# Two passes over an adjacency matrix on one core: the middle's per-node products taken out of the rounds, one more product per group in the second pass

## The chip, the cores and the metric

One core of a Trainium2 chip runs the whole program; its engines are TensorE (PE), VectorE (DVE), ScalarE (ACT), GpSimd (POOL) and SyncE (SP, which only issues transfers). The metric is the device time of one execution in microseconds (us). The kernel before takes 913.98 us, the median of three runs from 912.64 to 917.59.

## The reference

`adj` is 5120 x 5120 float32, `x` is 5120 x 64. What is computed, cut to what matters:

```python
e = concat(par_u0*par_u1*(diag_u*x[:2048] @ W_u) + x[:2048],
           par_i0*par_i1*(diag_i*x[2048:] @ W_i) + x[2048:])
h  = adj @ (adj.T @ e)                                   # the first pass
x1 = layernorm(x + layernorm(h)*gamma + beta + x)        # the middle, row by row
z  = x1 @ B.T
u  = tanh(concat(x1, t) @ W1 + b1) @ W2 + b2             # W1: 65 x 128, W2: 128 x 64
out = layernorm(x1 + u + adj @ z - rowsum(adj) * z)      # the second pass
```

## The kernel before, in words

**First pass.** `adj` is read in ten panels of 512 columns (J = 0 to 9), each in ten groups of 512 rows. SP loads a group's tile into `raw` (1 MB, five buffers). PE multiplies it by `E` (`mm_y`, L806), which gives the panel's part of `adj.T @ e`; and since `adj` times that needs the tile transposed, PE turns six of the ten groups (L791; ACT copies them to `AT`, L401), while DVE turns the other four from a second load in fourths of 32 partitions (`rawq`, issued by POOL in units of half a group, L263; `turn_vgroup`, L612). The next panel's loop multiplies them (`mm_h`, L835), and DVE adds the result to `hT`. Panel 0 is written out ahead of the loop: there `x` comes in four parts (L305), DVE scales it (L589), PE turns it (L762) and multiplies it by `W_u` or `W_i` (L773), DVE makes `E` of it (L598). DVE's program has `scale_x(1)`, which needs the second part of `x`, ahead of `make_e(0)`.

**Middle.** After the last panel comes a loop of rounds, a pipeline over ten groups of 512 nodes (`ROUNDS`): PE centres `h` (L881), ACT squares (L428, L434), DVE sums and scales (L693 to L712) with POOL's power between (L521), PE turns `x1` (L891), ACT copies it to `xT` (L417) and again, sorted, to `xS` (L419). PE then makes `Z` (L899) and the hidden layer (`w1`, L904), ACT its tanh (L446), PE the product with `w2c` (L912), and DVE adds that to `R` (L724). After the rounds PE makes `Zm`, which is `Z` with its rows in the order in which the second pass wants them, by 40 products of `xS` (L936), and ACT copies it (L457).

**Second pass.** `adj` is read again in pieces of 128 rows, each in four quarters of 1280 columns that land in 32 partitions each (`raw2`, five slots). Pieces 0 to 3 are issued by SP (quarters 0 and 1, partitions 0 to 63) and by ACT (quarters 2 and 3, partitions 64 to 127; L251), ACT's after its last round; from piece 4 on POOL issues all four, piece 4 only when PE has read `xS`, which lies in that slot. A group m is 256 rows, two pieces. DVE transposes it in blocks of 32 (L748), in four tiles h = 0 to 3, each in two halves c of a piece; the order is `TURNS`: (0,0), (1,0), (2,0), (0,1), (1,1), (2,1), (3,0), (3,1). There are three buffers for these tiles, so a tile's first half waits until PE has read the tile three before it. PE multiplies tile after tile by `Zm` into one sum (L967, 20 products a tile, two 64-column halves side by side), and after the second tile turns the group before (`turn_out`, L945). ACT and POOL finish the rows, SP stores them.

Of the kernel before, what the change touches and what calls it, by code (L numbers as in the profile page):

```python
# [25 lines left out]
ALU = mybir.AluOpType  # L26
# [3 lines left out]
P = 128  # L30
D = 64
# [26 lines left out]
LOAD_AT = {2: (4, 5), 5: (6, 7)}  # L58
# [9 lines left out]
ROUNDS = NG + 4  # L68
# [20 lines left out]
FIRST = 4  # L89
ZB = 8  # L90
# [12 lines left out]
BANK_X1T, BANK_HID, BANK_Z, BANK_U = 4, 5, 0, 1  # L103

BANK_ZM = 2
BANK_ACC = 6
BANK_OUT = 1


def build(nc, x, adj, W_u, diag_u, par_u, W_i, diag_i, par_i, ln_gamma, ln_beta, t, B, W1, b1, W2, b2, out):  # L110
    ctx = ExitStack()
    with ctx:
# [39 lines left out]
        hid = sb("hid", [P, G * P])  # L152
# [38 lines left out]

        xS = raw2[0:D, 0, :, :].rearrange("k b c -> k (b c)").rearrange("k (s q c) -> k s q c", q=Q, c=BLK)

        def slot_of(n):

            return (n + 1) % SLOTS
# [25 lines left out]
        x1_turned, xT_copied, z_mm, hid_mm, hid_made, u_mm = (  # L222
            sem(n) for n in ("x1_turned", "xT_copied", "z_mm", "hid_mm", "hid_made", "u_mm"))
        x1b_made, z_copied, r_ready = (sem(n) for n in ("x1b_made", "z_copied", "r_ready"))
        csums_made, cent_made, sel_made, ones_set = sem("csums_made"), sem("cent_made"), sem("sel_made"), sem("ones_set")
        xS_copied = sem("xS_copied")
        zm_mm, zm_copied = sem("zm_mm"), sem("zm_copied")
# [42 lines left out]
        def wait_slot(eng, n):  # L270

            if n >= SLOTS:
                m, c = divmod(n - SLOTS, PIECES)
                eng.wait_ge(tt_made, PIECES * TPG * m + TURNS.index((TPG - 1, c)) + 1)
            elif n == SLOTS - 1:
                eng.wait_ge(zm_mm, SETS // ZB)
            else:
                if n == 0:
                    eng.wait_ge(vt_made, HALVES * NV * NB)
                eng.wait_ge(p2_done, 2 * (NG * (NB - 1) + (2, 5, 9, 9)[n]))  # L280

        def set_runs(g):

            runs, b = [], 0
            while b < G * Q:
                q, j = divmod(g * G * Q + b, SETS)
                end = min(G * Q, b + SETS - j)
                runs.append((b, end, j, q))
                b = end
            return runs  # L290

        RUNS = [len(set_runs(g)) for g in range(NG)]
# [9 lines left out]
        def _(sp):  # L302
# [18 lines left out]
            def load_block(J, peeled):  # L321
                first_col = J * W if peeled else sp.snap(J * W)
                for g in range(NG):
                    if peeled and 1 <= g < len(X_PARTS):
                        load_x(g)
# [31 lines left out]
        def _(act):  # L357
# [55 lines left out]
            for i in range(ROUNDS):  # L413
                if 3 <= i < NG + 3:
# [3 lines left out]
                    for b0, b1, set0, q in set_runs(g):  # L418
                        act.copy(xS[:, set0:set0 + b1 - b0, q, :],  # L419
                                 ps[0:D, BANK_X1T, b0 * BLK:b1 * BLK].rearrange("k (j c) -> k j c", c=BLK)).then_inc(xS_copied, 1)  # L420
# [14 lines left out]
                if 3 <= i < NG + 3:  # L435
# [5 lines left out]
                    act.wait_ge(hid_mm, g + 1)  # L441
                    if g == 0:
                        act.wait_ge(hb_made, 1)
                    else:
                        act.wait_ge(u_mm, g)
                    act.activation(hid[:, :], ps[:, BANK_HID, :], ACT.Tanh, bias=hbias[:, 0:1]).then_inc(hid_made, 1)  # L446

# [7 lines left out]
            for b in range(SETS // ZB):  # L455
                act.wait_ge(zm_mm, b + 1)
                act.copy(Zm[:, b * ZB:(b + 1) * ZB, 0:D - 1],  # L457
                         ps[:, BANK_ZM + b % 2, :].rearrange("p (s d) -> p s d", d=D)[:, :, 0:D - 1]).then_inc(zm_copied, 1)

            def finish(m):  # L460
# [4 lines left out]
                for c in range(PIECES):  # L465
                    rows = slice(c * PROWS, (c + 1) * PROWS)
                    act.copy(accT[:, m % 2, rows].rearrange("p (i b e) -> p i b e", b=RB, e=SHARES),
                             acc(m)[:, rows].rearrange("p (b e i) -> p i b e", b=RB, e=SHARES)).then_inc(acc_copied, 1)
                act.wait_ge(o_turned, m + 1)
# [9 lines left out]

            for m in range(NG2):  # L480
                finish(m)
# [3 lines left out]
        def _(pool):  # L485
# [7 lines left out]
            for u in range(min(RQ, HALVES * NV)):  # L493
                load_unit(pool, 0, 0, u)
# [44 lines left out]
            def finish(m):  # L539
                tiles = slice(m * G2, (m + 1) * G2)  # L540
                wide = [P, G2, D]
                if m == 0:
                    pool.wait_ge(z_copied, NG)
                    pool.wait_ge(r_ready, NG)
# [23 lines left out]
            load_piece(FIRST)  # L568
            for m in range(NG2):
                for n in range(FIRST + 1 + PIECES * m, min(FIRST + 1 + PIECES * (m + 1), PIECES * NG2)):  # L570
                    load_piece(n)
# [4 lines left out]
        def _(dve):  # L576
# [61 lines left out]
            for g in range(NG - 1):  # L638
# [5 lines left out]
                for v in range(NV - 1):  # L644
                    if TURN_AT[VGROUPS[v]] == g:
# [39 lines left out]
            for i in range(ROUNDS):  # L685
# [33 lines left out]
                if i >= 4:  # L719
                    g = i - 4  # L720
                    dve.wait_ge(u_mm, g + 1)
                    dve.wait_ge(x1b_made, g + 1)
                    rg = R[:, g * G:(g + 1) * G, :]
                    dve.tensor_tensor(rg, rg, ps[:, BANK_U, 0:G * D].rearrange("p (t d) -> p t d", d=D),  # L724
                                      ALU.add).then_inc(r_ready, 1)
# [11 lines left out]

            dve.wait_ge(p2_done, 2 * NG * NB)
# [13 lines left out]
        def _(pe):  # L752
# [113 lines left out]
            pe.wait_ge(sel_made, 3)  # L866
# [18 lines left out]
            def turn_x1(g):  # L885
                pe.wait_ge(x1_ready, g + 1)
                if g:
                    pe.wait_ge(xT_copied, g)
                    pe.wait_ge(xS_copied, sum(RUNS[:g]))
# [4 lines left out]
            def mm_z(g):  # L894
# [7 lines left out]
                if g:  # L902
                    pe.wait_ge(hid_made, g)
                pe.matmul(ps[:, BANK_HID, :], w1[:, :], xT[:, g * G * P:(g + 1) * G * P],  # L904
# [92 lines left out]
```

## Time and profile before

| | us |
|---|---|
| median of three runs | 913.98 |
| the profiled execution | 912.9 |
| its span, first to last instruction | 911.2 |
| PE busy | 811.1 (89%) |
| DVE busy | 435.0 (48%) |
| POOL busy | 417.4 (46%) |
| ACT busy | 195.0 (21%) |

The execution's own time is 1.7 us more than its span. The page cuts the span into 40 slices of 22.8 us; the first pass fills the first 23 of them, the middle the next four, and the second pass the rest. "PE" counts matrix products, "PEld" the loading of their stationary operand. Each float32 product appears as two instructions in the trace, so a tile of the second pass is 20 of them. "clock" is the share of TensorE's full clock that was granted: 1.00 is 2.4 GHz and 0.50 is 1.2 GHz.

### The profile page before, as it was taken

The page shows a single profiled execution, that of the slowest core. Times are in us where ns is not written, and L with a number is a line of the kernel's source. Part 1 is how long each engine was busy: PE and PEld are TensorE (multiplying, and loading weights), DVE is VectorE, ACT ScalarE, POOL GpSimd, SP SyncE. Part 2 cuts the span into 40 slices and gives each one's busy share as a digit, 9 for nine tenths or more (in the row PEclk, how much of TensorE's full clock was granted, in tenths as well). Part 3 has the DMA queues.
Part 4 walks back from the last instruction along what each step waited for, and adds up shares of the span by engine and source line. Part 5 has one row for each costly group of instructions (what it writes and reads, how often), then busy time and mean ns, then how long its engine had stood idle before and what let it go on. Part 6 is the DMA issues. An engine that isn't in the chain of part 4 may idle for free.

```text
span 911.2 us, 16561 instructions
## 1 busy us (share of the span) xinstructions
PE 811.1 (89%) x6502; PEld 566.2 (62%) x6502; DVE 435.0 (48%) x497; ACT 195.0 (21%) x378; POOL 417.4 (46%) x646
## 2 busy tenths in 40 slices
PE   1889999999999999999999999996878787877875
PEld 1666677777677777777677667773545454545543
DVE  0233233333323333324233376257877777778782
ACT  1223223223232222223223234310010000101010
POOL 7545444443444452634444054223464645455432
PEclk9999999999999999999999999858888887979797
DMA  8999999999999999999999132168999999999970
GB/s 212 298 299 269 294 315 298 299 297 299 310 286 307 304 303 298 307 299 304 290 312 301 32 116 102 69 228 308 359 359 365 340 386 347 373 348 371 352 249 6
DMA packets 132087, 255.44 MB, mean 280 GB/s; under 512 B 50028, under 2 KB 50132, under 8 KB 132052
## 3 DMA queue, kind: packets, MB, share of 16 engines
q0 software_dynamic: 64768, 136.75, 47.8%
q1 hardware_dynamic: 65840, 112.91, 38.0%
q10 hardware_dynamic: 1444, 5.30, 1.6%
q8 instruction: 24, 0.39, 0.2%
q14 instruction: 11, 0.09, 0.0%
HBM read 253.21 MB, written 1.31 MB: 279 GB/s over the span
## 4 chain that ended last, share of the span: by engine, by line
PE 84%; DVE 7%; DMA 5%; ACT 1%; issue 1%; ACTq 1%; POOL 0%; SPq 0%; POOLq 0%; DVEq 0%
PE ps L967 23%; PE ps L806 20%; PE ps L835 19%; PE ps L791 12%; DVE tt L748 6%; DMA raw<-in_adj_dram 3%; PE ps L817 2%; DMA X<-in_x_dram 2%; PE ps L945 1%; PE ps L773 1%; PE ps L899 1%; PE ps L904 1%; PE ps L912 1%; PE ps L881 1%; ACTq L251 1%
## 5 line engine op out<-in xcount | busy, mean ns | idle before, releaser
L263 POOL DMA_DIRECT2D rawq<-in_adj_dram x320 | 225.9, 714 | 227.7 <-DVE VT L612 221.1
L967 PE MATMUL ps<-tt,Zm 128*64 128x256 f32 x1600 | 224.3, 446 | 62.5 <-DVE tt L748 61.6
L748 DVE STREAM_TRANSPOSE tt<-raw 128x1280 f32<-128x1280 f32 x160 | 230.9, 1487 | 77.9 <-PE ps L967 66.4
L967 PEld LDWEIGHTS ps<-tt,Zm 128*64 128x64 f32 x1600 | 141.4, 162 | 137.8 <-issue 89.8
L806 PE MATMUL ps<-raw,E 128*64 128x256 f32 x1600 | 191.9, 385 | 0.0
L401 ACT COPY AT<-ps 128x1024 f32<-128x1024 f32 x120 | 115.6, 1015 | 287.2 <-PE ps L835 286.8
L806 PEld LDWEIGHTS ps<-raw,E 128*64 128x64 f32 x1600 | 114.7, 139 | 58.4 <-issue 3.3
L619 DVE TENSOR_TENSOR hT<-hT,ps 128x512 f32<-128x512 f32 x60 | 41.2, 687 | 182.0 <-PE ps L835 182.0
L791 PE MATMUL ps<-ident,raw 128*128 128x128 f32 x960 | 117.9, 276 | 0.0
L791 PEld LDWEIGHTS ps<-ident,raw 128*128 128x128 f32 x960 | 103.7, 141 | 21.2 <-issue 20.8
L835 PE MATMUL ps<-AT,y 128*64 128x256 f32 x960 | 116.8, 385 | 0.0
L251 POOL DMA_DIRECT2D raw<-in_adj_dram x144 | 92.6, 650 | 33.0 <-PE ps L936 27.1
L612 DVE STREAM_TRANSPOSE VT<-rawq 128x1024 f32<-128x1024 f32 x80 | 94.5, 1219 | 0.0
L624 DVE TENSOR_TENSOR hT<-hT,ps 128x256 f32<-128x256 f32 x80 | 30.0, 417 | 117.2 <-PE ps L835 117.2
L835 PEld LDWEIGHTS ps<-AT,y 128*64 128x64 f32 x960 | 63.7, 137 | 35.6 <-issue 9.0
L835 PE MATMUL ps<-VT,y 128*64 128x256 f32 x640 | 76.1, 380 | 0.7 <-ACT y L385 0.7
L547 POOL TENSOR_TENSOR oz<-Z,ot 128x128 f32<-128x128 f32 x20 | 7.9, 397 | 131.7 <-ACT ot L472 131.7
L835 PEld LDWEIGHTS ps<-VT,y 128*64 128x64 f32 x640 | 45.7, 137 | 23.8 <-ACT y L385 0.8
L472 ACT COPY ot<-ps 128x130 f32<-128x130 f32 x20 | 5.3, 268 | 191.0 <-PE ps L945 191.0
L521 POOL TENSOR_TENSOR rstd<-sqsum,minus_half 128x4 f32<-128x4 f32 x20 | 20.0, 1014 | 20.0 <-DVE sqsum L679 20.0
L817 PEld LDWEIGHTS ps<-add_halves,yT 128*128 128x128 f32 x160 | 18.6, 192 | 5.5 <-ACT yT L379 5.1
L817 PE MATMUL ps<-add_halves,yT 128*128 128x64 f32 x160 | 20.0, 278 | 1.9 <-DVE out_sel L663 1.9
(85 smaller groups left out, 384.1 us busy)
## 6 DMA issues: line engine op xcount, KB each, us to landing
raw<-in_adj_dram SPq DMA_DIRECT2D x100, 1024.0 KB, 7.4
raw<-in_adj_dram POOLq DMA_DIRECT2D x144, 640.0 KB, 10.8
rawq<-in_adj_dram POOLq DMA_DIRECT2D x320, 128.0 KB, 5.6
raw<-in_adj_dram SPq DMA_DIRECT2D x8, 640.0 KB
raw<-in_adj_dram ACTq DMA_DIRECT2D x8, 640.0 KB
out_dram<-X SPq DMA_DIRECT2D x20, 64.0 KB, 4.4
X<-in_x_dram SPq DMA_DIRECT2D x1, 512.0 KB, 9.7
X<-in_x_dram SPq DMA_DIRECT2D x1, 384.0 KB, 17.4
```

The costliest lines, as they stand in the source:

```text
L251: eng.dma_start(raw2[q * BLK:(q + 1) * BLK, slot_of(n), :, :], src).then_inc(landed, 16)
L263: eng.dma_start(rawq[q * BLK:(q + 1) * BLK, slot, :, :], src).then_inc(rawq_in[slot], 16)
L401: act.copy(AT[:, PGROUPS.index(g), 2 * u:2 * u + 2, :], ps[:, b0:b0 + 2, :]).then_inc(at_ready, 1)
L612: dve.transpose(VT[:, v, :, rows].rearrange("p j (b r) -> p j b r", r=BLK), blocks).then_inc(vt_made, 1)
L619: dve.tensor_tensor(cols, cols, ps[:, BANK_P2 + g % 2, :], ALU.add).then_inc(h_added, 1)
L624: ins = dve.tensor_tensor(cols, cols, sums_h, ALU.add)
L748: dve.transpose(tt[:, v % TBUF, :, rows].rearrange("p j (b r) -> p j b r", r=BLK), blocks).then_inc(tt_made, 1)
L791: ins = pe.transpose(ps[:, BANK_T + k, r * P:(r + 1) * P], raw[:, g % RAW, r, k * P:(k + 1) * P], ident[:, :])
L806: ins = pe.matmul(ps[half * D:(half + 1) * D, BANK_YT + c, 0:WC], E[:, i, :], raw[:, g % RAW, r + half, c * WC:(c + 1) * WC], start=(i < 2 ...
L817: ins = pe.matmul(ps[:, BANK_Y, (v * CH + k) * D:(v * CH + k + 1) * D], yT[:, v, k * P:(k + 1) * P], add_halves[:, :], start=True, stop=True)
L835: ins = pe.matmul(ps[half:half + D, BANK_P2 + g % 2, c * HN:(c + 1) * HN], y[:, v, k, :], src[:, i, k, c * HN:(c + 1) * HN], start=(k < 2) ...
L967: ins = pe.matmul(acc(m)[half:half + D, :], Zm[:, k, :], tt[:, v % TBUF, i, :], start=(k < 2), stop=(k >= SETS - 2))
```

## The change

It does three things. In panel 0 the second part of `x` is loaded ahead of the first tile, and the fourths of the panel are issued two units at a time after POOL's groups 0, 2, 4 and 6 instead of four units at the very start. In the middle, the hidden layer, its tanh, the product with `w2c` and its addition leave the rounds, and so do the sorted copies `xS` and the 40 products for `Zm`: `Zm` is now filled by 16 copies of `Z` from one block of 32 partitions to another, 14 on ACT inside the rounds and two on DVE behind them; with that a fifth piece is loaded before the pass by SP and ACT. In the second pass each group has a product for the hidden layer at its start (`mm_hid`), two tanh instructions on ACT (`make_hid`), and one more product into the group's sum after the third tile (`add_u`), with `w2z`, a copy of `w2c` with a last column of zeros.

```diff
-LOAD_AT = {2: (4, 5), 5: (6, 7)}
+LOAD_AT = {0: (0, 1), 2: (2, 3), 4: (4, 5), 6: (6, 7)}
+TURN_FIRST = (3, 5, 7)
-ROUNDS = NG + 4
+ROUNDS = NG + 3
-FIRST = 4
+FIRST = 5
...
+        def sort_z(copy, q, b):
+            return copy(Zm[q * BLK:(q + 1) * BLK, b:SETS:Q, 0:D - 1], Z[b * BLK:(b + 1) * BLK, q * TPQ:(q + 1) * TPQ, 0:D - 1])
...
# SP, ahead of panel 0
+            load_x(1)
             load_block(0, True)
...
# ACT, in a round
-                    for b0, b1, set0, q in set_runs(g):
-                        act.copy(xS[...], ps[0:D, BANK_X1T, ...]).then_inc(xS_copied, 1)
...
-                    act.activation(hid[:, :], ps[:, BANK_HID, :], ACT.Tanh, bias=hbias[:, 0:1]).then_inc(hid_made, 1)
+                    for q in range(Q):
+                        if ((q + 1) * TPQ - 1) // G == g:
+                            act.wait_ge(z_copied, g + 1)
+                            for b in range(Q if q < Q - 1 else Q // 2):
+                                sort_z(act.copy, q, b).then_inc(zm_act, 1)
...
# POOL, ahead of panel 0
-            for u in range(min(RQ, HALVES * NV)):
-                load_unit(pool, 0, 0, u)
...
# DVE, in a round
-                    dve.wait_ge(u_mm, g + 1)
-                    dve.tensor_tensor(rg, rg, ps[:, BANK_U, 0:G * D]..., ALU.add).then_inc(r_ready, 1)
...
# DVE, after panel 0 and after the rounds
+            dve.wait_ge(cent_made, 3)
+            dve.tensor_copy(w2z[:, 0:D - 1], w2c[:, 0:D - 1]).then_inc(sel_made, 1)
+            dve.memset(w2z[:, D - 1:D], 0.0).then_inc(sel_made, 1)
...
+            dve.wait_ge(z_copied, NG)
+            for b in range(Q // 2, Q):
+                sort_z(dve.tensor_copy, Q - 1, b).then_inc(zm_dve, 1)
...
# PE, second pass
+            def mm_hid(m):
+                if m:
+                    pe.wait_ge(hid_made, PIECES * m)
+                pe.matmul(ps[:, BANK_HID, 0:ROWS2], w1[:, :], xT[:, m * ROWS2:(m + 1) * ROWS2],
+                          start=True, stop=True).then_inc(hid_mm, 1)
+            def add_u(m):
+                pe.wait_ge(hid_made, PIECES * (m + 1))
+                pe.matmul(acc(m)[0:D, :], w2z[:, :], hid[:, m % 2, :], start=False, stop=False).then_inc(hid_read, 1)
...
             for m in range(NG2):
+                mm_hid(m)
...
+                    if t == 2:
+                        add_u(m)
```

On PE, in the middle of the rounds of the kernel before: one round from the turn of `x1` on, with its place in the next one. `hT` holds `xT`, `w` is `w1`.

```order
L891 MATMUL ps<-ident,x 64x128 x4
L881 MATMUL ps<-centre,hT 128x128 x4
L912 MATMUL ps<-w2c,hid 128x64 x4
L835 MATMUL ps<-VT,y 64x256 x8
L899 MATMUL ps<-BTc,hT 128x64 x4
L904 MATMUL ps<-hT,w 128x512
```

The same round on PE in the changed kernel, and after the last round its first group of the second pass:

```order
L883 MATMUL ps<-ident,x 64x128 x4
L874 MATMUL ps<-centre,hT 128x128 x4
L828 MATMUL ps<-VT,y 64x256 x8
L891 MATMUL ps<-BTc,hT 128x64 x4
...
L898 MATMUL ps<-hT,w 128x256
L944 MATMUL ps<-tt,Zm 64x256 x30
L904 MATMUL ps<-hid,w2z 64x256
L944 MATMUL ps<-tt,Zm 64x256 x10
```

Of the six steps the hidden layer's two are gone, and one product now leads each group and one stands ahead of its fourth tile.

On ACT, the rounds' last steps and what follows, of the kernel before (`raw` is `xS`):

```order
L417 COPY hT<-ps 64x512
L419 COPY raw<-ps 64x16x32
L440 COPY Z<-ps 128x256
L446 ACTIVATE hid<-ps,hbias 128x512
L251 DMA raw<-in_adj_dram 32x4x1280 x8
L457 COPY Zm<-ps 128x8x63 x5
L467 COPY accT<-ps 128x128 x2
```

And of the changed kernel:

```order
L408 COPY hT<-ps 64x512
L428 COPY Z<-ps 128x256
L282 COPY Zm<-Z 32x10x63 x2
L249 DMA raw<-in_adj_dram 32x4x1280 x10
L450 ACTIVATE hid<-ps,hbias 128x4x32 x2
L461 COPY accT<-ps 128x128 x2
L450 ACTIVATE hid<-ps,hbias 128x4x32 x2
```

The transfers of ACT now stand behind the sorting copies and are ten instead of eight; the tanh has moved behind them.

On POOL, at the very start, of the kernel before:

```order
L492 MEMSET minus_half 128x4
L263 DMA rawq<-in_adj_dram 32x8x128 x16
L495 MEMSET hT 128x4096
L500 TENSOR_TENSOR X<-X 128x256
L502 TENSOR_TENSOR X<-X,bet 128x256
```

And of the changed kernel:

```order
L489 MEMSET minus_half 128x4
L490 MEMSET hT 128x4096
L495 TENSOR_TENSOR X<-X 128x256
L497 TENSOR_TENSOR X<-X,bet 128x256
L261 DMA rawq<-in_adj_dram 32x8x128 x8
```

The first fourths are issued after the first group of `E` is made, half as many at a time.

## Rows read from the trace of the kernel before

**Rows 1.** The page's 40 slices of 22.8 us: GB/s moved.

```profile
GB/s 212 298 299 269 294 315 298 299 297 299 310 286 307 304 303 298 307 299 304 290 312 301 32 116 102 69 228 308 359 359 365 340 386 347 373 348 371 352 249 6
```

**Rows 2.** Waits after 600 us: who waited for whom, total us, times, longest.

```profile
DVE tt L748 <- PE ps L967: 66.4, 58, 5.2
PE ps L967 <- DVE tt L748: 61.6, 19, 5.3
...
DVE tt L748 <- DMA raw<-in_adj_dram: 4.6, 2, 2.4
```

**Rows 3.** Chain that ended last, in the second pass: start us, us, what.

```profile
638.06 6.22 PE ps L967 x40
644.88 4.52 PE ps L967 x40
649.42 2.92 DVE tt L748 x2
652.47 6.09 PE ps L967 x40
...
666.74 7.47 PE ps L967 x40
...
682.40 6.22 PE ps L967 x40
```

**Rows 4.** Stretches of the pass: length, busy PE, PEld, DVE, ACT, POOL, clock, DMA, GB/s.

```profile
638.60:642.00 3.40, 3.40 (x20) 2.38 (x18) 2.10 (x2) 0.00 (x0) 1.04 (x2) 0.50 0.99 339
...
665.90:672.70 6.80, 5.96 (x28) 3.75 (x30) 4.86 (x4) 0.00 (x0) 2.32 (x4) 0.50 1.02 385
```

**Rows 5.** Timeline of the start, PE: start us, us, engine line op, count, idle before.

```profile
10.22 1.97 PE L773 MATMUL ps<-wu,hT 64*128 64x64 f32 x8 [0.67 <-ACT hT L371]
...
21.11 1.06 PE L762 MATMUL ps<-ident,hT 128*64 128x128 f32 x4 [8.93 <-DVE hT L589]
...
24.74 3.35 PE L806 MATMUL ps<-raw,E 128*64 128x256 f32 x16
```

**Rows 6.** Timeline of the rounds, DVE and PE.

```profile
536.07 0.42 DVE L693 SCALAR_TENSOR_TENSOR a<-ps,rstd 128x256 f32<-128x256 f32 x1 [0.80 <-POOL rstd L521]
...
540.04 1.06 PE L881 MATMUL ps<-centre,hT 128*128 128x128 f32 x8
540.14 0.42 DVE L693 SCALAR_TENSOR_TENSOR a<-ps,rstd 128x256 f32<-128x256 f32 x1 [0.80 <-POOL rstd L521]
...
546.15 1.06 PE L881 MATMUL ps<-centre,hT 128*128 128x128 f32 x8
...
571.87 0.42 DVE L693 SCALAR_TENSOR_TENSOR a<-ps,rstd 128x256 f32<-128x256 f32 x1 [0.45 <-POOL rstd L521]
...
576.38 0.42 DVE L707 SCALAR_TENSOR_TENSOR x<-a,rstd 128x256 f32<-128x256 f32 x1 [1.13 <-POOL rstd L521]
```

**Rows 7.** Groups by line, 524 to 585 us: busy us, mean ns, idle before.

```profile
L904 PE MATMUL ps<-hT,w 64*128 64x512 f32 x20 | 10.7, 617 | 0.0
L912 PE MATMUL ps<-w2c,hid 128*128 128x64 f32 x73 | 9.8, 276 | 1.4 <-ACT hid L446 1.4
...
L417 ACT COPY hT<-ps 64x512 f32<-64x512 f32 x10 | 5.7, 567 | 0.1
```

**Rows 8.** Timeline from the rounds' end into the pass.

```profile
584.16 9.13 ACTq L251 DMA_DIRECT2D raw<-in_adj_dram  x8
...
593.76 4.30 DVE L748 STREAM_TRANSPOSE tt<-raw 128x1280 f32<-128x1280 f32 x3 [6.50 <-DMA raw<-in_adj_dram]
...
600.46 4.30 DVE L748 STREAM_TRANSPOSE tt<-raw 128x1280 f32<-128x1280 f32 x3 [2.40 <-DMA raw<-in_adj_dram]
...
605.33 11.78 PE L967 MATMUL ps<-tt,Zm 128*64 128x256 f32 x80 [0.87 <-ACT Zm L457]
...
620.88 4.30 DVE L748 STREAM_TRANSPOSE tt<-raw 128x1280 f32<-128x1280 f32 x3 [2.19 <-DMA raw<-in_adj_dram]
```

**Rows 9.** A stretch while only ACT's transfers run, columns as in Rows 4.

```profile
590.00:600.00 10.00, 9.87 (x47) 9.68 (x47) 4.30 (x3) 1.69 (x3) 0.00 (x0) 0.50 0.51 210
```

More of the change, by code:

```diff
@@ L150, in build @@
         y = sb("y", [P, 2, CH, D])
-        hid = sb("hid", [P, G * P])
+        hid = sb("hid", [P, 2, ROWS2])
+        w2z = sb("w2z", [H, D])
         accT = sb("accT", [P, 2, ROWS2])
@@ L279, in wait_slot @@
                     eng.wait_ge(vt_made, HALVES * NV * NB)
[L280 to L292, printed above, removed]
+                    eng.wait_ge(p1_done, 2 * NG * NB)
+                eng.wait_ge(p2_done, 2 * (NG * (NB - 1) + (0, 2, 5, 9, 9)[n]))
+        def sort_z(copy, q, b):
+            return copy(Zm[q * BLK:(q + 1) * BLK, b:SETS:Q, 0:D - 1], Z[b * BLK:(b + 1) * BLK, q * TPQ:(q + 1) * TPQ, 0:D - 1])
         def acc(m):
@@ L323, in load_block @@
                 for g in range(NG):
-                    if peeled and 1 <= g < len(X_PARTS):
-                        load_x(g)
+                    if peeled and 1 <= g < len(X_PARTS) - 1:
+                        load_x(g + 1)
                     if peeled and g == NG // 2:
@@ L454, in _, with make_hid @@
                 load_piece(n)
[L455 to L458, printed above, removed]
+            def make_hid(m):
+                act.wait_ge(hid_mm, m + 1)
+                if m == 0:
+                    act.wait_ge(hb_made, 1)
+                if m >= 2:
+                    act.wait_ge(hid_read, m - 1)
+                for c in range(PIECES):
+                    rows = slice(c * PROWS, (c + 1) * PROWS)
+                    act.activation(hid[:, m % 2, rows].rearrange("p (b e i) -> p i b e", b=RB, e=SHARES),
+                                   ps[:, BANK_HID, rows].rearrange("p (i b e) -> p i b e", b=RB, e=SHARES),
+                                   ACT.Tanh, bias=hbias[:, 0:1]).then_inc(hid_made, 1)
             def finish(m):
@@ L565, in load_piece @@
                     load_quarter(pool, n, q, raw2_pool[slot_of(n)])
-            load_piece(FIRST)
             for m in range(NG2):
-                for n in range(FIRST + 1 + PIECES * m, min(FIRST + 1 + PIECES * (m + 1), PIECES * NG2)):
+                for n in range(FIRST + PIECES * m, min(FIRST + PIECES * (m + 1), PIECES * NG2)):
                     load_piece(n)
@@ L865, in _ @@
             pe.wait_ge(cent_made, 3)
-            pe.wait_ge(sel_made, 3)
+            pe.wait_ge(sel_made, 5)
             with pe.Fori(1, NB) as J:
@@ L901, in mm_z @@
                 ins.then_inc(z_mm, 1)
-                if g:
-                    pe.wait_ge(hid_made, g)
-                pe.matmul(ps[:, BANK_HID, :], w1[:, :], xT[:, g * G * P:(g + 1) * G * P],
+            def mm_hid(m):
+                if m:
+                    pe.wait_ge(hid_made, PIECES * m)
+                pe.matmul(ps[:, BANK_HID, 0:ROWS2], w1[:, :], xT[:, m * ROWS2:(m + 1) * ROWS2],
                           start=True, stop=True).then_inc(hid_mm, 1)
-            def mm_u(g):
-                pe.wait_ge(hid_made, g + 1)
-                if g:
-                    pe.wait_ge(r_ready, g)
-                for r in range(G):
-                    ins = pe.matmul(ps[:, BANK_U, r * D:(r + 1) * D], hid[:, r * P:(r + 1) * P], w2c[:, :],
-                                    start=True, stop=True)
-                ins.then_inc(u_mm, 1)
+            def add_u(m):
+                pe.wait_ge(hid_made, PIECES * (m + 1))
+                pe.matmul(acc(m)[0:D, :], w2z[:, :], hid[:, m % 2, :], start=False, stop=False).then_inc(hid_read, 1)
             mm_h(NB, 0)
@@ L928, in _ @@
                     mm_z(i - 3)
-            def make_zm(b):
-                if b >= 2:
-                    pe.wait_ge(zm_copied, b - 1)
-                for i in range(ZB):
-                    ins = pe.matmul(ps[:, BANK_ZM + b % 2, i * D:(i + 1) * D],
-                                    xS[:, b * ZB + i, :, :].rearrange("k q c -> k (q c)"), BTc[:, :], start=True, stop=True)
-                ins.then_inc(zm_mm, 1)
             def turn_out(m):
@@ L947, in turn_out @@
                 ins.then_inc(o_turned, 1)
-            pe.wait_ge(xS_copied, sum(RUNS))
             pe.wait_ge(h_scaled, NG)
             pe.wait_ge(sq1_made, NG)
-            for b in range(SETS // ZB):
-                make_zm(b)
-            pe.wait_ge(r_ready, NG)
             pe.wait_ge(h_added, H_FREE + NG * NB)
             pe.wait_ge(ones_set, 1)
-            pe.wait_ge(zm_copied, SETS // ZB)
+            pe.wait_ge(zm_act, Q * Q - Q // 2)
+            pe.wait_ge(zm_dve, Q // 2)
             for m in range(NG2):
+                mm_hid(m)
                 if m >= 2:
```

43 lines of the change are left out of this document (13 added, 30 removed).

## Prediction

> **What bounds the kernel now.** I read the slices first, for the stages: transfers run at about 300 GB/s through the first pass, almost stop for four slices, and run at 340 to 386 in the second pass [rows 1]. Then the waits after 600 us, the chain and the timeline at the two seams.
>
> The second pass is a loop of PE and DVE. PE waits for DVE 19 times, 61.6 us in all, DVE for PE 66.4, and DVE for a transfer only 4.6, which is the start [rows 2]. The chain shows the loop [rows 3]: forty instructions of PE (two tiles), 4.52 for the next forty, then two turns of DVE (2.92) while PE stands still, since a group's first tile needs the buffer that PE frees with its last. From start to start the three groups shown take 14.41, 14.27 and 15.66, and this triple repeats: 18 groups from 638.06 to the end, 14.78 in the mean. The second forty always take 4.52, the first 6.09, 6.22 or 7.47. What differs is the clock: after the gap of 3.05 it is at 0.50, which is 1.2 GHz, for 3.4 us or for 6.8 [rows 4], and that costs 1.6 to 2.95 a group.
>
> The middle is first a loop of PE. A round takes 6.11 from one centring to the next [rows 6] with PE never idle; before PE has the full load, DVE with POOL's power sets 4.07 (536.07 to 540.14). At its end ACT, which issues half of each of the first pieces, comes to that only at 584.16; the second of them is there at 600.46, and PE starts the pass at 605.33, held by ACT's copies of `Zm` [rows 8].
>
> At the very start PE makes the second turn of `x` at 21.11, though its last product was done at 12.19 (10.22 + 1.97); it waited for DVE, which waited for the second part of `x` [rows 5].
>
> **Part A, panel 0.** The second part of `x` now stands in SP's queue ahead of the first tile, and 2 MB of fourths are gone from the first 14 us. In front of the first product stand 0.13, 0.26 and 1.05 MB; at the first slice's 212 GB/s [rows 1] that is 6.8 us plus a few us of start. So PE, free at 12.19, is the next that is late: turn at 12.2, first product 3.63 later as now (24.74 - 21.11), at 15.8. That is 8.9 earlier. Behind it panel 0 is a loop of PE, so the shift stays if the loads keep up. Ten tiles, `x` and the first six units are 10.5 + 1.3 + 3.1 = 14.9 MB, wanted by about 62 us; at the first slices' rates (212, 298, 299) 16.6 MB have come by then. It is close, so I allow for a loss of up to 4. The two instructions for `w2z` and their wait stand ahead of the first `turn_y`, which waits for DVE: 0.4. I take -8.5, between -9 and -4. The POOL loop's loads are moved past nothing that waits for them: the fourths are turned at DVE's groups 3, 5 and 7, three groups behind their issue.
>
> **Part B, the middle to the pass's third group.** Out of PE's round go the hidden layer (10.7 us for ten groups) and the product with `w2c` (9.8) [rows 7]. A round of PE becomes 6.11 - 2.05 + a little overlap, about 4.2, so DVE's 4.07 is what comes next; its addition to `R` goes too. The tenth group's scaling then comes six rounds after 540.14, at 564.6 instead of 571.87: -7.3.
>
> Against that stand the sorting copies on ACT. Each is 630 elements; 512 take 0.567 [rows 7], so about 0.7, four of them 2.8. Two fours (rounds 5 and 7) stand ahead of the next square, for which DVE's sums wait, and so delay the loop; the free side is that ACT loses tanh and `xS` copies. Nothing of them gives 0, all 5.6; I take 1.5 each, 3.0 together. The last `x1` is then made at 576.38 - 7.3 + 3.0 = 572.1. From there to ACT's transfers: `x1` 0.42, turn 0.63, copy 0.57, products 1.10, copy of `Z` 0.37, four hand-overs of 0.1, two sorts 1.4, and 1.0 because PE, with little to do in the last rounds, may fall to the low clock: 5.9. So ACT issues at 578.0 instead of 584.16. The two sorts on DVE lie beside ACT's and beside the wait for the pieces.
>
> The first group needs the second piece, 16.3 after ACT's first issue (584.16 to 600.46), and one turn of 1.43: PE starts at 595.8, 9.5 before the 605.33 of now. `Zm` is complete long before, so its products and their copies cost nothing any more, and the transfers set the start.
>
> Then the loads decide. Alone, ACT's halves come 6.7 apart [rows 8] at 210 GB/s with DMA busy 0.51 [rows 9]: half the paths. Now there are five halves in that queue instead of four, and POOL's pieces join when the first group's fourth tile is turned, at about 601. If they share evenly, the fifth half lands near 624, and DVE would wait for it at group 2; then that group starts at 630, 8 earlier than now (638.06). If the queue drains alone, it starts at 625, 13 earlier. The wait of 2.19 at 620.88 shows that even four halves were late. I take -10.
>
> The Trainium skill's page "SBUF — State Buffer", section "Door 1: The DMA port swizzle", speaks against the fifth early piece: partitions 0 to 63 and 64 to 127 each reach only 8 of the 16 ports. The trace agrees with its 0.51 and 210 GB/s. By the page's 218 GB/s a half of 1.31 MB would take 6.0 (an estimate) instead of the measured 6.7, and group 2 would start some 3 us earlier than in the even case; the measured value is the one I use.
>
> **Part C, the pass.** `mm_hid` is issued when PE begins its 3.05 of idle time and lies inside it; ACT's tanh follows its copies of the sum and has until the third tile ends, over 8 us (6.09 and half of 4.52) [rows 3]. `add_u` stands between the third and fourth tile, on PE, which is the loop. 512 columns take 1.07 for the two instructions [rows 7]; 256 take 0.45, of which nothing is side by side. The fourth tile behind it is late by as much, and with it DVE's next turn. 18 groups: +8.1. DVE's turns of the fourth tile are done by then and do not hide it.
>
> The bounds are set by the clock. Above: if each group had the long slow stretch, it would take 15.66 + 0.45, which is +1.33 a group, +24 in all. Below: if the product in the gap kept the clock at 2.4 GHz, the first forty would take 4.52; but a group moves 5.24 MB, and the fastest slice of 386 GB/s allows 13.6, so the gain ends at 1.2 a group, -21. I take +8.1, the same mix of slow stretches.
>
> **Sum.** 912.9 (span 911.2 and 1.7 around it) - 8.5 - 10 + 8.1 = 902.5 for an execution like the profiled one. The median is 1.1 above that execution, so I predict 903.
>
> **Rivals.**
> *The clock stays up.* The product at the head of the group cuts the idle time from 3.05 to 2.6. For: each slow stretch begins at or just behind a gap [rows 3, 4], nowhere else in a group. Against: the gap remains most of what it was, and two thirds of a group is already dense. If half the groups lose their slow stretch (about 2.0), that is -1.0 + 0.45 a group: 912.9 - 18.5 - 10 = 884. If all do, transfers bind: 873. The Trainium skill's page "TensorE: Matmul & The Clock Gate", section "Why this matters for your kernels", asks for no idle gaps of this length between bursts; by that rule the shorter gap would favour this rival. The rows show no shorter gap in this loop, so the trace cannot say.
> *The loads take the gains.* Panel 0's tiles and fourths, now all wanted 9 us sooner, come late (-4 instead of -8.5), and the fifth half is late at group 2 (-5): 912.9 - 9 + 8.1 = 912. For: the 14.9 of 16.6 MB above, and the 2.19 wait. Against: in panel 0 no wait for a tile shows now.
> *The clock gets worse.* `add_u` lengthens the group, and the low stretch is the 6.8 one in every group: 912.9 - 18.5 + 24 = 918, slower than before. It decides from 1.03 a group on (18.5 / 18). For: one group of three has it now. Against: nothing in the change lengthens the gap.
>
> **How the numbers follow.** The forecast has 0.56, with its own range from 896 to 910; the clock staying up 0.22; the loads taking the gains 0.13; the worse clock 0.09. The range from 884 to 914 leaves out the full gain of the first rival and most of the last one. A change of 0.5% is 4.6 us, about what a measurement can tell: faster means under 909.4, slower over 918.6. The forecast gives 0.49 of its 0.56 to faster, the first rival all 0.22, the second 0.02: 0.73. Slower is half of the third rival: 0.05. The rest is 0.22.
>
> **What would show it.** A: the first `mm_y` at about 15.8, and the panels' `turn_y` 8.5 earlier. B: rounds of 4.1 to 4.3, longer behind the fours of sorting copies; ACT's transfers issued at about 570 on the new axis (578.0 less A's 8.5); the first product of the pass 17.8 behind that; waits of DVE for a transfer at groups 1 and 2. C: groups of 15.2 in the mean, 4.97 for the last two tiles with `add_u`, and the same 0.50 clock behind each gap. If groups of under 14 or over 16 appear, the clock has decided and the forecast is wrong; if the first product is later than 19, part A is.

## The result and the profile after

The changed kernel takes 884.18 us, the median of four runs from 881.32 to 888.41; the kernel before beside it 913.31 (911.81 to 917.59). The ratio is 0.9677, with a 95% interval from 0.9644 to 0.971: 29 us faster, where 11 were forecast. The profiled execution took 881.32 with a span of 879.6, so against the 912.9 of before there are 31.6 us to find. It was the fastest of the four; the median lies 2.9 above it. The ratios here and below, and the time of the experiment e5, are of fast executions alone: two of e5's ten, over 920 us, were in a slower state.

**The start.** PE's timeline, columns as in rows 5:

```profile
11.08 1.06 PE L755 MATMUL ps<-ident,hT 128*64 128x128 f32 x4
...
14.71 3.68 PE L799 MATMUL ps<-raw,E 128*64 128x256 f32 x16
```

The second turn of `x` (11.08) starts without the 8.93 us of waiting that rows 5 show, and the first product of panel 0 comes at 14.71 instead of 24.74: 10.0 earlier.

**The rounds.** The timelines of DVE, ACT and PE; the rows of DVE answer to those of rows 6:

```profile
526.66 0.42 DVE L690 SCALAR_TENSOR_TENSOR a<-ps,rstd 128x256 f32<-128x256 f32 x1 [0.80 <-POOL rstd L516]
530.73 0.42 DVE L690 SCALAR_TENSOR_TENSOR a<-ps,rstd 128x256 f32<-128x256 f32 x1 [0.80 <-POOL rstd L516]
...
538.48 2.94 ACT L282 COPY Zm<-Z 32x630 f32<-32x630 f32 x4
538.92 0.42 DVE L690 SCALAR_TENSOR_TENSOR a<-ps,rstd 128x256 f32<-128x256 f32 x1 [0.80 <-POOL rstd L516]
...
542.20 0.87 DVE L676 TENSOR_REDUCE sqsum<-sq 128x4 f32<-128x260 f32 x2 [0.68 <-ACT sq L416]
543.76 0.42 DVE L690 SCALAR_TENSOR_TENSOR a<-ps,rstd 128x256 f32<-128x256 f32 x1 [0.69 <-POOL rstd L516]
...
551.70 0.87 DVE L676 TENSOR_REDUCE sqsum<-sq 128x4 f32<-128x260 f32 x2 [1.22 <-ACT sq L416]
...
559.61 2.93 ACT L282 COPY Zm<-Z 32x630 f32<-32x630 f32 x4
...
563.19 1.97 PE L891 MATMUL ps<-BTc,hT 64*128 64x64 f32 x8 [3.54 <-ACT hT L408]
```

The first of them stands 9.4 earlier than its fellow of rows 6 (526.66 and 536.07): what the start gained is still there after nine panels. A round is now 4.07 where PE's 6.11 was. Four sorting copies on ACT take 2.94; behind the first four DVE's sum waits 0.68 for ACT's square, behind the second four 1.22, and the round of the first is 4.84 long (538.92 to 543.76). A third four (559.61) stands behind the last square, ahead of ACT's last copies of `xT`; PE waits 3.54 for the first of these and then takes 1.97 for eight products that took 1.10 in the rounds (clock 0.50 from 563.2 to 569.0).

**The seam to the second pass**, ACT's transfers, PE and DVE, to be read against rows 8:

```profile
569.31 0.83 ACTq L249 DMA_DIRECT2D raw<-in_adj_dram  x1
...
586.55 9.21 PE L944 MATMUL ps<-tt,Zm 128*64 128x256 f32 x60 [14.43 <-DVE tt L741]
...
614.41 8.48 DVE L741 STREAM_TRANSPOSE tt<-raw 128x1280 f32<-128x1280 f32 x6 [5.99 <-DMA raw<-in_adj_dram]
620.25 7.27 PE L944 MATMUL ps<-tt,Zm 128*64 128x256 f32 x40 [6.52 <-DVE tt L741]
```

ACT comes to its transfers 14.9 earlier than before, the pass starts 18.8 earlier (586.55 against 605.33), and group 2 starts 17.8 earlier (620.25 against 638.06), with DVE 5.99 late for the fifth half. Less the 9.4 of the start, the middle is worth 8.4 up to there.

**The pass.** The chain, columns as in rows 3: a whole group, the heads of four more, and that of the slowest one:

```profile
650.92 4.54 PE ps L944 x40
...
658.35 0.21 PE ps L904
658.56 0.06 PE ps L944
658.62 0.16 PE ps L904
658.78 2.21 PE ps L944 x19
661.01 2.92 DVE tt L741 x2
...
664.07 5.86 PE ps L944 x40
...
678.54 4.54 PE ps L944 x40
...
691.69 4.54 PE ps L944 x40
...
704.84 5.95 PE ps L944 x40
...
773.47 7.46 PE ps L944 x40
```

`add_u` is L904, and it holds up the fourth tile by 0.43 (658.35 to 658.78). What is new is the 4.54 at a group's head: forty instructions at the same pace as in its dense part. Rows 3 have no such head; there it takes 6.09, 6.22 or 7.47 in every group. The stretches show the clock, columns as in rows 4:

```profile
650.95:654.35 3.40, 3.40 (x32) 2.75 (x34) 3.40 (x3) 0.00 (x0) 1.02 (x2) 1.00 1.02 396
664.10:667.50 3.40, 3.40 (x20) 2.28 (x22) 2.61 (x2) 0.00 (x0) 1.04 (x2) 0.60 1.04 402
...
773.50:780.30 6.80, 6.80 (x36) 4.39 (x38) 4.86 (x4) 0.00 (x0) 1.04 (x2) 0.56 1.04 397
```

Behind the one gap PE goes on at 2.4 GHz, behind the next it falls to 1.2 for most of the stretch. A group that keeps the clock is 13.15 long, from 650.92 to 664.07. Of the 17 groups from 620.25 on 9 are that; the others are 14.47 to 16.07. Their mean is 14.01, against 14.74 for the 17 groups of before from 638.06 on, none of which kept the clock.

The 31.6 are thus 9.4 of the start, 8.4 of the middle up to group 2, and 13.8 of the pass behind that (911.2 - 638.06 = 273.14 before, 879.6 - 620.25 = 259.35 after).

### The profile page after: what moved, and what is told of

The parts are those of the page before. It is cut to its first block, busy times and chain, and to the rows that moved or that the text cites. A ratio compares the mean times of both kernels' runs of the same rounds, so it can differ in the third digit from the quotient of the medians.

```text
span 879.6 us, 16372 instructions
## 1 busy us (share of the span) xinstructions
PE 776.2 (88%) x6402; PEld 542.6 (62%) x6402; DVE 430.6 (49%) x491; ACT 207.0 (24%) x405; POOL 414.4 (47%) x642
## 4 chain that ended last, share of the span: by engine, by line
PE 82%; DVE 8%; DMA 4%; ACT 2%; ACTq 1%; issue 1%; POOL 1%; SPq 0%; POOLq 0%; DVEq 0%
PE ps L944 20%; PE ps L799 20%; PE ps L828 20%; PE ps L784 13%; DVE tt L741 6%; DMA raw<-in_adj_dram 4%; PE ps L810 2%; PE ps L766 1%; PE ps L924 1%; ACTq L249 1%; PE ps L891 1%; ACT Zm L282 1%; PE ps L755 1%; PE ps L904 1%; ACT hT L362 1%
## 5 line engine op out<-in xcount | busy, mean ns | idle before, releaser
L944 PE MATMUL ps<-tt,Zm 128*64 128x256 f32 x1600 | 210.0, 412 | 66.0 <-DVE tt L741 66.0
L944 PEld LDWEIGHTS ps<-tt,Zm 128*64 128x64 f32 x1600 | 136.4, 148 | 125.6 <-issue 69.7
L249 POOL DMA_DIRECT2D raw<-in_adj_dram x140 | 90.1, 650 | 32.4 <-DVE tt L741 30.8
L461 ACT COPY accT<-ps 128x128 f32<-128x128 f32 x40 | 8.7, 269 | 63.5 <-PE ps L944 63.5
L592 DVE SCALAR_TENSOR_TENSOR E<-ps,pp,X 128x256 f32<-128x256 f32 x10 | 4.8, 484 | 37.2 <-PE ps L766 37.2
```

Of the source, the lines that this page charges most:

```text
L249: eng.dma_start(raw2[q * BLK:(q + 1) * BLK, slot_of(n), :, :], src).then_inc(landed, 16)
L944: ins = pe.matmul(acc(m)[half:half + D, :], Zm[:, k, :], tt[:, v % TBUF, i, :], start=(k < 2), stop=(k >= SETS - 2))
```

## The experiments

Each ratio is against runs of the kernel before on the same chip; its medians there were 912.85, 913.3 and 913.1. "Undisturbed" is a group whose first forty instructions take 4.54. This table sums up the second pass of the kernels in which only its groups were changed; "idle" is PE's at the group's head, and 17 groups are counted, from the third on, in the one profiled execution of each kernel.

| | idle, us | undisturbed group, us | groups undisturbed | ratio |
|---|---|---|---|---|
| before | 3.12 | none seen | 0 of 17 | 1 |
| one product in its gap (e2) | 2.50 | 12.72 | 1 | 0.9983 |
| five products in its gap (e12) | 0.77 | 12.72 | 13 | 0.9726 |
| one product in its dense part (e3) | 3.12 | 13.49 | 12 | 0.9917 |
| changed | 2.50 | 13.15 | 9 | 0.9677 |
| hidden layer in the dense part (e1) | 3.13 | 13.77 | 3 | 0.9872 |
| one more product in the dense part (e5) | 2.50 | 13.92 | 5 | 1.0013 |
| that and four in the gap (e11) | 0.77 | 13.92 | 15 | 0.9694 |
| four products in the gap (e4) | 0.78 | 13.15 | 14 | 0.9586 |
| `turn_out` in the gap (e8) | 1.91 | 12.38 | 3 | 0.9621 |

**Is it the shorter gap?** First the changed kernel with its gap whole again: the hidden layer's product is issued behind the second tile of the group before.

```diff
+            mm_hid(0)
             for m in range(NG2):
-                mm_hid(m)
...
+                    if t == 1 and m + 1 < NG2:
+                        mm_hid(m + 1)
```

> The changed kernel, with each group's hidden-layer product issued behind the second tile of the group before, in the middle of PE's dense work, instead of at the head of PE's idle time. Same instructions, only that idle time is whole again (3.05 us without a product). Theory (the product inside the idle time keeps the clock at 2.4 GHz): the slow stretch of 1.6 to 2.95 us is back in every group; groups of 14.8 to 15.6 us instead of 14.0, so 884 becomes 898 to 913. Rival (the clock stays up because a group has become longer or because of the product ahead of the fourth tile, wherever the other one stands): slow stretches stay as rare as now, only 0.45 a group is added to the loop, 884 becomes 892 at most.

Measured: 901.17, ratio 0.9872 [0.9818, 0.9925]. That lies in the theory's range, and the whole gain of the pass is gone: from group 2 to the end the profiled execution takes 279.6 (903.8 - 624.16), against 259.35 in the changed kernel and 273.14 before. It was the slowest of its four, 4.3 above their median, which does not close that distance. But the edit also makes the group 0.62 longer, so it does not yet say which of the two did it.

Then only the shorter gap, in the kernel before: one product that nobody reads at each group's head.

```diff
             for m in range(NG2):
+                pe.matmul(ps[:, BANK_HID, 0:ROWS2], w1[:, :], xT[:, m * ROWS2:(m + 1) * ROWS2], start=True, stop=True)
```

> The kernel before, with one more product of 256 columns at the head of each second-pass group, whose result nobody reads; it is pure extra work. Theory: it cuts PE's idle time, about half of the groups lose their slow stretch, and the kernel gets faster by the extra work: 18 groups times 0.7 to 1.5 us, 913 becomes 886 to 901. Rival: work inside the idle time changes nothing, 913 stays 913.

Measured: 911.69, ratio 0.9983 [0.9951, 1.0015]. The theory missed. The chain of this kernel:

```profile
665.00 4.54 PE ps L968 x40
...
677.72 6.12 PE ps L968 x40
...
692.02 7.49 PE ps L968 x40
...
707.68 6.22 PE ps L968 x40
```

One group keeps the clock, and then the triple of 14.3, 15.67 and 14.4 runs to the end, as in the kernel before. A gap of 2.5 alone saves nothing.

And only the longer group, in the kernel before: the same product behind the third tile, with the gap left at 3.12.

```diff
+                    if t == 2:
+                        pe.matmul(ps[:, BANK_HID, 0:ROWS2], w1[:, :], xT[:, m * ROWS2:(m + 1) * ROWS2], start=True, stop=True)
```

> The kernel before, with the same extra product placed behind the third tile of each group instead. Theory: the idle time is as before and the loop is 0.45 us longer, so slow stretches stay in every group: 913 becomes 921, between 915 and 930 as the mix of short and long slow stretches moves. Rival (the longer group is what spares the slow stretches): 913 becomes 900 or less.

Measured: 904.19, ratio 0.9917 [0.9881, 0.9953]: 0.8% faster, with 20 more products on the path, of which nobody reads any. This theory missed too, with the wrong sign. The chain:

```profile
654.10 4.54 PE ps L967 x40
...
667.59 4.54 PE ps L967 x40
...
681.09 4.54 PE ps L967 x40
...
694.58 4.54 PE ps L967 x40
...
708.08 7.37 PE ps L967 x40
...
724.40 6.05 PE ps L967 x40
```

Four groups of 13.49 keep the clock behind a gap of 3.12, two lose it, and so on. So the same gap may cost 2.8 us or nothing.

**Is it the moment at which the gap falls?** If it is, a longer group can also be bad. The changed kernel with one unread product behind the third tile:

```diff
                     if t == 2:
                         add_u(m)
+                        pe.matmul(ps[:, 3, 0:ROWS2], w1[:, :], xT[:, m * ROWS2:(m + 1) * ROWS2], start=True, stop=True)
```

> The changed kernel with one more unread product of 256 columns behind the third tile; PE's idle time stays as the change has it (2.5 us and the hidden layer's product). The undisturbed group grows from 13.15 to between 13.5 and 13.8. Theory formed from the last four runs (whether a gap is followed by the low clock depends on when it falls, so on the length of the group, as well as on the gap): the share of groups with a slow stretch changes from the one third of now; at a length near the 13.77 of the kernel with the product in the dense part most groups are slow, and 884 becomes 898 to 908. Rival (the shorter gap alone spares the clock, whatever the group's length): the share stays a third, 884 becomes 889 to 895.

Measured: 915.3, ratio 1.0013 [0.9976, 1.005]: 31 us more than the changed kernel, for 20 products of 0.77 each on the path, which are 15.4. The theory had the direction, but not the size: its range ended at 908. The profiled execution was the fastest of all (905.61). Its chain:

```profile
692.21 4.54 PE ps L944 x40
...
706.13 6.22 PE ps L944 x40
...
721.74 7.51 PE ps L944 x40
...
738.63 5.91 PE ps L944 x40
```

After five groups of 13.92 a triple of 15.6, 16.89 and 15.29 sets in, which has no undisturbed group, and stays. The gap is the 2.5 of the changed kernel. The gap's size alone is out as a cause, and so is the extra product as such: the same one at the same place spared groups in e3 and costs groups here. That the moment of the gap decides is the reading that fits both; no run changed a group's length without also changing what PE does in it.

**Does a gap that is filled end it?** The changed kernel with four unread products behind `mm_hid`, so that 0.78 of the gap is left:

```diff
                 mm_hid(m)
+                for _ in range(4):
+                    pe.matmul(ps[:, 3, 0:ROWS2], w1[:, :], xT[:, m * ROWS2:(m + 1) * ROWS2], start=True, stop=True)
```

> The changed kernel, with four more unread products behind the hidden layer's at the head of each group, 2.15 us of work in an idle time of 3.05 us. Theory: no group has a slow stretch any more; every group takes the 13.15 us that the undisturbed ones take now, or 13.4 if the transfers of 5.24 MB bind at 390 GB/s: 884 becomes 866 to 875. Rival (the product in the idle time has no part in it): 884 stays, or rises by what of the four products the idle time does not hold.

Measured: 874.69, ratio 0.9586 [0.9533, 0.964], at the upper end of the theory's range: it had no group slow, and 3 of 17 are. The same four products in the kernel with the longer group:

```diff
                 mm_hid(m)
+                for _ in range(4):
+                    pe.matmul(ps[:, 3, 0:ROWS2], ...)
...
                     if t == 2:
                         add_u(m)
+                        pe.matmul(ps[:, 3, 0:ROWS2], ...)
```

> The changed kernel with one unread product behind the third tile, which alone made every group slow (ratio 1.0013), and now also four unread products in the gap (idle 0.78). Theory (the group's length matters only through the moment at which the gap falls; without a gap there is nothing to punish): groups of 13.92 almost throughout, 878 to 888. Rival (the longer group, or the work added in its dense part, brings the low clock by itself): groups of 15 and more remain, 900 or more.

Measured: 884.89, ratio 0.9694 [0.9656, 0.9731], against 1.0013 without them. Its chain, at the place where the triple set in above:

```profile
692.21 4.54 PE ps L946 x40
...
706.13 4.54 PE ps L946 x40
...
720.05 4.54 PE ps L946 x40
```

And five such products at the head of each group of the kernel before, where one did nothing:

```diff
             for m in range(NG2):
+                for _ in range(5):
+                    pe.matmul(ps[:, BANK_HID, 0:ROWS2], w1[:, :], xT[:, m * ROWS2:(m + 1) * ROWS2], start=True, stop=True)
```

> The kernel before with five products that nobody reads at the head of each group (idle about 0.8 instead of 3.12), nothing else changed; with one such product nothing was gained (ratio 0.9983). Theory (all of the pass's gain is the clock behind the gap, and needs no part of the change): groups of 12.7 undisturbed, 12.8 to 13.3 with the loads, 18 groups, 879 to 888. Rival (the gap is not the cause; what the change moved out of the middle or the loads is): groups of 14.3 to 14.8 as before, 905 or more.

Measured: 886.22, ratio 0.9726 [0.9677, 0.9776]: 27 us for work that is thrown away. Of the waits of this kernel behind 575 us (columns as in rows 2), and its groups:

```profile
DVE tt L748 <- DMA raw<-in_adj_dram: 12.4, 5, 8.4
```

```profile
661.82 4.54 PE ps L969 x40
...
674.53 6.22 PE ps L969 x40
...
688.94 4.54 PE ps L969 x40
```

Two of the five waits are the start (8.39 and 1.93); the other three, 2.1 in all, lie in the pass: groups of 12.72 ask for more than the transfers give. And 4 of 17 groups still lose the clock, two behind 0.77 of idle time and two behind the 1.11 and 2.47 that such waits left. A filled gap makes the low stretch rare, not impossible.

**Useful work in the gap.** The changed kernel with `turn_out` of the group before at the group's head, behind `mm_hid`:

```diff
                 mm_hid(m)
+                if m:
+                    turn_out(m - 1)
...
-                    if t == 1 and m:
-                        turn_out(m - 1)
```

> The changed kernel with the turn of the group before (four instructions, 0.66 us) moved from behind the second tile to the head of the group, behind the hidden layer's product, into PE's idle time. The undisturbed group shrinks from 13.15 to about 12.5, under the 13.3 that 5.24 MB need at 394 GB/s. Theory: with 1.2 us of work in the idle time slow stretches get rare, and the transfers become the bound: groups of 13.3 to 13.6, 884 becomes 871 to 877. Rival (the new length falls as badly as that of the kernel with only the gap's product, 12.72): slow in nearly every group, 14.0 or more, 884 stays or rises.

Measured: 878.19, ratio 0.9621 [0.9574, 0.9667], between the two theories, and not surely better than the changed kernel's 0.9677 [0.9644, 0.971]. Its idle time is the shorter one, 1.91, and only 3 of 17 groups are undisturbed; but a low stretch costs 1.4 to 1.7 there, and an undisturbed group is 0.77 shorter.

**The start by itself.** The changed kernel with panel 0 as before:

```diff
-LOAD_AT = {0: (0, 1), 2: (2, 3), 4: (4, 5), 6: (6, 7)}
-TURN_FIRST = (3, 5, 7)
+LOAD_AT = {2: (4, 5), 5: (6, 7)}
+TURN_FIRST = (1, 4, 7)
...
-            load_x(1)
...
+            for u in range(min(RQ, HALVES * NV)):
+                load_unit(pool, 0, 0, u)
```

> The changed kernel with panel 0 as before: second part of x behind the first tile, four units of fourths at the very start. Theory (the first panel's gain of 9.4 us, seen from the panels' first turn on, is kept to the end): 884 becomes 893 to 894. Rival (part of the gain at the start is given back later, since the second pass's groups lock to the clock differently): 884 becomes something from 884 to 890.

Measured: 892.4, ratio 0.9769 [0.9724, 0.9814]. Undoing it costs 8.2, nearer to the theory (893 to 894) than to the rival, though the rival's 890 is only 2.4 away. PE's first product is where it was, at 25.23:

```profile
21.60 1.06 PE L756 MATMUL ps<-ident,hT 128*64 128x128 f32 x4 [9.01 <-DVE hT L584]
...
25.23 3.68 PE L800 MATMUL ps<-raw,E 128*64 128x256 f32 x16
```

**The transfers at the seam.** SP issues all four quarters of the first five pieces, and ACT none:

```diff
-                for q in (0, 1):
+                for q in (0, 2, 1, 3):
...
-            for n in range(FIRST):
-                load_piece(n)
...
-                    dve.wait_ge(raw2_sp[n], 32)
-                    dve.wait_ge(raw2_act[n], 32)
+                    dve.wait_ge(raw2_sp[n], 64)
```

> The changed kernel with all four quarters of the first five pieces issued by SP, which is free during the rounds, instead of half of them by ACT after its last round. Theory (ACT's late halves set the start of the second pass, and the fifth one makes DVE wait 5.99 us): the first product comes at about 576 instead of 586.55 and the waits of the first three groups go; 884 becomes 866 to 872. Rival (the rounds and the sorted copies of Z set the start, the transfers only seem to): 884 becomes 881 to 884.

Measured: 869.56, ratio 0.95 [0.9453, 0.9547]: 14.6 less than the changed kernel. No turn at the start waits for a transfer any more, by DVE's timeline and PE's first product:

```profile
575.57 8.48 DVE L733 STREAM_TRANSPOSE tt<-raw 128x1280 f32<-128x1280 f32 x6
```

```profile
581.31 9.40 PE L936 MATMUL ps<-tt,Zm 128*64 128x256 f32 x60 [3.88 <-DVE tt L733]
```

In the changed kernel the fifth half makes DVE wait 5.99 and the first one 8.53; by this run both were the price of issuing half of each piece late, behind ACT's work. The first product was expected at 576 and came at 581.31. The profiled execution, the slowest of four (866.42 to 872.51), was that late already at the rounds: the scaling that stands at 518.67 in the changed kernel stands at 523.99 here, behind a first pass that the edit does not touch.

**Together.** SP's issue and the four products in the gap:

```diff
-                for q in (0, 1):
+                for q in (0, 2, 1, 3):
...
                 mm_hid(m)
+                for _ in range(4):
+                    pe.matmul(ps[:, 3, 0:ROWS2], ...)
```

> The changed kernel with SP issuing all four quarters of the first five pieces (ACT none) and four products that nobody reads behind mm_hid, which fill the gap (idle 0.78). Each edit alone was worth 9.5 and 14.6 against the changed kernel. Theory (the two are independent: one is the start of the pass, the other the clock in its groups): groups of 13.15 throughout from the third on, 857 to 863. Rival (the loads were what the earlier start used up, and faster groups then wait for them): 866 or more, with waits of DVE for transfers in the middle of the pass.

Measured: 852.31, ratio 0.934 [0.9304, 0.9376], some 5 below the theory's range. The two gains are 24.1 by themselves and 31.9 together. Not all of the 7.8 beyond the sum is the edits': the profiled execution of e7 comes to the rounds 6.6 later than this one (523.99 and 517.43) in code that the two share. Some of that is the clock again. The same sixteen products at the end of panel 0, by PE's timeline, in e7 and here:

```profile
71.21 3.51 PE L802 MATMUL ps<-add_halves,yT 128*128 128x64 f32 x16 [2.17 <-DVE out_sel L653]
```

```profile
67.92 1.99 PE L802 MATMUL ps<-add_halves,yT 128*128 128x64 f32 x16 [2.18 <-DVE out_sel L653]
```

The granted clock is 0.52 there in e7 and 1.00 here, behind the same gap. Besides, the pass's second group takes 13.15 here and 14.84 in e7. A stretch of 110 us in the middle of this kernel's pass, columns as in rows 4:

```profile
640.00:750.00 110.00, 103.00 (x794) 74.17 (x793) 94.86 (x67) 17.46 (x76) 66.26 (x120) 1.00 1.04 398
```

And that with `turn_out` in the gap and three products behind it (0.42 idle):

```diff
                 mm_hid(m)
+                if m:
+                    turn_out(m - 1)
+                for _ in range(3):
+                    pe.matmul(ps[:, 3, 0:ROWS2], ...)
...
-                    if t == 1 and m:
-                        turn_out(m - 1)
```

> The changed kernel with three edits at once: SP issues all four quarters of the first five pieces (ACT none), turn_out of the group before stands at the group's head behind mm_hid, and behind it three products that nobody reads fill the rest of the gap (idle about 0.6 instead of 2.5). Theory (the low clock comes only behind a long gap; PE and DVE bound the undisturbed group): groups of 12.4 as the undisturbed ones with turn_out in the gap, where the loads keep up; at the 398 GB/s of the fastest slices a group's 5.24 MB take 13.2, so I expect groups of 12.8 to 13.3, a kernel of 850 to 860. Rival (the transfers bind at once, and the waits for them open new gaps that bring the low clock back): DVE waits for transfers in most groups, groups over 13.8, 866 or more.

Measured: 848.77, ratio 0.9285 [0.9246, 0.9323], 1.2 below the theory's range. The intervals of this ratio and of the one above overlap, though all four runs of this kernel (845.93 to 849.05) lie below all four of the other (852.23 to 854.0), on the same chip: it is probably the faster, by 3.5. Undisturbed groups are 12.38, but then the loads bind, as DVE's timeline shows:

```profile
745.73 9.91 DVE L733 STREAM_TRANSPOSE tt<-raw 128x1280 f32<-128x1280 f32 x7 [0.61 <-DMA raw<-in_adj_dram]
...
759.12 9.91 DVE L733 STREAM_TRANSPOSE tt<-raw 128x1280 f32<-128x1280 f32 x7 [0.89 <-DMA raw<-in_adj_dram]
```

These two turns stand 13.39 apart, the pace of the transfers. Both kernels compute all of the reference and beat the changed one.

## Why the prediction was right or wrong

**Part A was right.** The mechanism is the one described, and -8.5 was measured as -9.4 in the trace, just outside the part's own -9, and 8.2 by undoing it. The first product came a microsecond sooner than the 15.8 worked out.

**Part B was right up to its size.** Taken were -10 up to group 2 and measured -8.4, which is the case of even sharing (8). Most of its steps stand too: rounds of 4.07 (about 4.2), a sorting copy at 0.73 (0.7), ACT's transfers 5.4 earlier beyond part A (6.2), the first product 9.4 (9.5). The 5.4 for 6.2 is partly luck, since two errors offset each other. The two delays by sorting copies were 0.68 and 1.22 of waiting instead of 1.5 each, and the last `x1` starts 6.1 earlier beyond part A (560.91 for 576.38) where 4.3 were worked out. But from there to ACT's transfers it takes 8.4 (to 569.31) instead of 5.9: the third four of sorting copies, which ACT ends at 562.54, holds up the copy of `xT` in that stretch and has no term in the prediction. The middle's parts were not undone one by one on the chip; this reading is the trace's alone.

**Part C failed, in the step "the same mix of slow stretches".** `add_u` itself was right: 0.43 a group instead of 0.45, +7.7 in 18 groups. But the mix changed. The excess of a group over its undisturbed length was 14.74 - 12.72 = 2.02 before (the 12.72 is that of the same group in e2 and e12) and is 14.01 - 13.15 = 0.86 now; 1.16 by 17 groups are 19.7 us. That is nearly all of the miss: 902.5 - 19.7 is 882.8, and the profiled execution took 881.3; the last group, with a head of 5.99 instead of 7.49, is another 1.5.

The first rival had the time (884, if half of the groups lose their slow stretch; 9 of 17 did). Its mechanism was half of the truth. It held that the shorter gap keeps the clock up; e2 has the same gap and saves nothing, e5 has it and loses more. What the runs show is two things. The low clock comes behind a gap, since products that nobody reads take most of it away at all three lengths of group where they were put (e4, e11, e12). And whether a gap is followed by it hangs on the group's length as well as on the gap: at 3.12 of idle time none of 17 groups was spared in the kernel before, 12 were when 0.77 was added elsewhere. Why one length spares the clock and another does not stays open; that it is the moment at which the gap comes is argued, not shown. So the change's gain in the pass came with `add_u`'s and `mm_hid`'s time more than with what they compute. It was luck: nothing in the change was made for it, and in e5 another 0.77 threw it away.

The Trainium skill's page "TensorE: Matmul & The Clock Gate", section "HAM oscillation — how this bites in real kernels", gives as its rule to leave TensorE no idle gap over a certain length. The runs agree that the low clock comes behind gaps, but not that their length decides: gaps of 2.5 are followed by it in 16 of 17 groups of e2, and gaps of 3.12 are not in 12 of 17 of e3.

The third rival (the clock gets worse) had a longer group bring the long stretch into every group. e5, 0.77 longer, goes part of that way: from its seventh counted group on none keeps the clock, and every third has the long stretch (16.89). The second rival's late fifth half was real, 5.99 of waiting, but it was in the forecast already.

The lower bound of part C took 386 GB/s as the most that the transfers give, 13.6 a group. In e10 they gave 398 over 110 us, and groups of 13.15 were sustained.

## What to carry to other kernels

Where a loop leaves TensorE idle once per turn, read the granted clock behind each gap before pricing a change of the loop's length: 0.77 us on the path moved the whole loop between two patterns here, down in e3 and up in e5, so the price of such a change is not its own duration. What helped in all three kernels where it was tried was to fill the gap down to about 0.8 us, with products that nobody reads; needed work that filled less of it (e8, down to 1.91) left the low clock in most groups. Then count what is left of the low clock. And a result that comes from such a pattern belongs to the pattern: before keeping or dropping an edit for its time, run it once with the gap filled.

## What was not expected of the hardware

- Adding work made the kernel before faster twice: 20 unread products on the critical path gave 0.9917 (e3), and 100 in the gaps 0.9726 (e12). In e4 and e11 it did the same for two other kernels.
- The pattern can lock: the same three group lengths in turn until the end (14.3, 15.67, 14.4 in e2; 15.6, 16.89, 15.29 in e5). Why it sets in after one undisturbed group or after five was not settled.
- Even 0.42 of idle time (e9) was followed by the low clock in three of the 17 groups, and moving `turn_out` into the gap (e8) left it in 14 of 17.
- Transfers of all four quarters ran at 398 GB/s over 110 us, of which PE was busy for 103 and DVE for 95 (e10), where the best slice of the kernel before had 386 [rows 1].
